# Reordered and finer loads, and waits per head, in the prologue of a fused two-layer cross-attention kernel

### Which function is being tuned?

```python
def layer0(x, ctx, mask, Wq, bq, Wk, bk, Wv, bv, Wo, bo, gamma, beta):   # 16 heads of 64
    q = (x @ Wq + bq).reshape(B, 1024, 16, 64)
    k = (ctx @ Wk + bk).reshape(B, 77, 16, 64)
    v = (ctx @ Wv + bv).reshape(B, 77, 16, 64)
    scores = einsum('bqhd,bkhd->bhqk', q, k) / sqrt(64)
    p = softmax(where(mask, -inf, scores))
    x = x + einsum('bhqk,bkhd->bqhd', p, v).reshape(B, 1024, 1024) @ Wo + bo
    return layernorm(x) * gamma + beta

def layer1(x, enc, pad_mask, ...):                                       # enc is ctx again
    z, xBC, dt = split(rms(x, norm_w) @ in_proj_w)
    xBC = silu(causal_conv4(xBC)); dt = softplus(dt + dt_bias); A = -exp(A_log)
    h_t = h_(t-1) * exp(dt A) + (dt x_t) outer B_t;  y_t = h_t C_t + D_skip x_t
    x = x + rms(y * silu(z), gnorm_w) @ out_proj_w
    q, k, v = layernorm(x) @ Wq, enc @ Wk, enc @ Wv                      # 8 heads of 32
    return x + softmax(where(pad_mask, -1e9, q k^T / sqrt(32))) v @ Wo
```

### Which lines change?

Loads on SP's queue before: ctxT, Wk in four, WqT in two, xT and the mask of tile 0, rows, Wv, Wo, l1 (1 MB), in_proj, out_proj. After: ctxT, Wk in four, WqT in four, xT, Wv, the first half of l1 (layer 1's Wv and Wk), Wo, rows, in_proj, out_proj, the second half of l1 (Wo and Wq). The first tile's mask goes to ACT's queue. ACT runs a small copy early, which brings its table load with it. Wk's tile changes its layout in SBUF and in the host's arrangement, with the same 2 KB per partition in each load. In the first tile a group of scores waits only for the qk0 fills of its own heads. On ACT, the mask of tile 1 and the exponential of A_log come after the prologue's moves. Two of DVE's four moves into qk0 come after its second pass over the bias row, and ACT makes one move into qk0 instead of two before its own second pass. On DVE, the layer 1 mask rows come after the first tile's score shifts.

```diff
--- before.py
+++ after.py
@@ -141,6 +141,8 @@
...
 K_SPLIT = [(j, j + J0 // 4) for j in range(0, J0, J0 // 4)]
+K_LOADS = [(j, j + 2) for j in range(0, J0, 2)]
+Q_LOADS = 4
 J_SPLIT = [(0, J0 // 2), (J0 // 2, J0)]
...
@@ -388,6 +390,10 @@
...
                 sp.dma_start(xT[:, :, :], a["xT"][t]).then_inc(ld_xT, 16)
+                if t:
+                    load_mask(t)
+
+            def load_mask(t):
                 sp.wait_ge(mask_ready, t)
@@ -400,18 +406,20 @@
...
             sp.dma_start(ctxT[:, :, :], a["ctxT"]).then_inc(ld_ctx, 16)
-            for part in range(len(K_SPLIT)):
-                sp.dma_start(wk[:, part], a["Wk"][part]).then_inc(ld_wk[part], 16)
-            for part in range(2):
-                js = slice(part * J0 // 2, (part + 1) * J0 // 2)
+            sp.dma_start(wk[:, 0:2], a["Wk"][0]).then_inc(ld_wk[0], 16)
+            for part, (j0, j1) in enumerate(K_LOADS[1:], 1):
+                sp.dma_start(wk[:, j0:j1], a["Wk"][part]).then_inc(ld_wk[part], 16)
+            for part in range(Q_LOADS):
+                js = slice(part * J0 // Q_LOADS, (part + 1) * J0 // Q_LOADS)
                 sp.dma_start(wqT[:, js, :], a["WqT"][:, js, :]).then_inc(ld_wq[part], 16)
             load(0)
-            sp.dma_start(rv[:, :], a["rows"].partition_broadcast(P)).then_inc(ld_small, 16)
             sp.dma_start(wv[:, :, :], a["Wv"]).then_inc(ld_wv, 16)
+            sp.dma_start(wl1[:, 0:2], a["l1"][:, 0:2]).then_inc(ld_l1_kv, 16)
             sp.dma_start(wo[:, :, :], a["Wo"]).then_inc(ld_wo, 16)
-            sp.dma_start(wl1[:, :, :, :], a["l1"]).then_inc(ld_l1, 16)
+            sp.dma_start(rv[:, :], a["rows"].partition_broadcast(P)).then_inc(ld_rows, 16)
             sp.dma_start(w_in[:, :, :], a["in_proj"]).then_inc(ld_win, 16)
             sp.dma_start(w_out[:, :, :], a["out_proj"]).then_inc(ld_wout, 16)
+            sp.dma_start(wl1[:, 2:4], a["l1"][:, 2:4]).then_inc(ld_l1_qo, 16)
             for iterations in (FIRST, SECOND, REST, LAST):
@@ -551,7 +559,7 @@
...
             pool.tensor_scalar(w_in[:, :, 0:DI], w_in[:, :, 0:DI], 0.5, None, ALU.mult).then_inc(win_ready, 1)
-            pool.wait_ge(ld_small, 32)
+            pool.wait_ge(ld_rows, 16)
             pool.wait_ge(consts, 4)
@@ -580,7 +588,8 @@
...
             act.dma_start(cols[:, :], a["cols"]).then_inc(ld_cols, 16)
-            act.dma_start(mask1_w[:, :], a["mask1"].partition_broadcast(P)).then_inc(ld_small, 16)
+            act.dma_start(mask_w[:, :], a["maskT"][:, 0:P // 4]).then_inc(ld_mask, 16)
+            act.dma_start(mask1_w[:, :], a["mask1"].partition_broadcast(P)).then_inc(ld_mask1, 16)
 
@@ -752,7 +761,9 @@
...
 
-            half = (QK_FILL + VT_FILL) // 2
+            act.wait_ge(zeroed, 1)
+            act.copy(junk[:, 0:1], hn[:, 0:1])
+            half = QK_FILL + 2
             act.wait_ge(consts, 3)
@@ -769,8 +780,6 @@
...
                     moves((range(QK_FILL, half), range(half, VT_FILL))[part])
-            act.wait_ge(ld_small, 32)
-            act.activation(a_neg, a_neg, ACT.Exp).then_inc(aneg_exp, 1)
 
@@ -778,9 +787,12 @@
...
             whole_only = {x_move, gate_tanh, xn_move, u_square, s1_exps, u_move, seg_exps, p1_move, x2_square}
-            run_steps(FIRST, steps, whole_only, carried_only)
+            run_steps(FIRST, [s for s in steps if s[0] is not mask], whole_only, carried_only)
             act.wait_ge(consts, 2)
             moves(range(VT_FILL, QK1_FILL))
+            mask(1)
+            act.wait_ge(ld_rows, 16)
+            act.activation(a_neg, a_neg, ACT.Exp).then_inc(aneg_exp, 1)
             early = steps.index((s0_exps_first, 0)) + 1
@@ -1060,18 +1072,9 @@
...
                                              ALU.mult, ALU.add).then_inc(bias_rest if part else pro_dve, 1)
-                if part == 0:
-                    moves(range(QK_FILL, VT_FILL))
-
-
-            dve.wait_ge(ld_small, 32)
-            dve.tensor_scalar(keep1[:, :], mask1_u8, -1.0, 1.0, ALU.mult, ALU.add)
-            for r, part in enumerate(bf16_parts(MASKED1, 3)):
-                dve.tensor_scalar(mrow1[32 * r:32 * r + 1, :, :],
-                                  mask1_u8[32 * r:32 * r + 1, :].unsqueeze(1).to_broadcast([1, H1, SK]),
-                                  part, None, ALU.mult)
-            dve.wait_ge(aneg_exp, 1)
-            dve.tensor_scalar(a_neg, a_neg, -1.0, -1e30, ALU.mult, ALU.max).then_inc(prep, 1)
+                moves((range(QK_FILL, QK_FILL + 3), range(QK_FILL + 3, VT_FILL))[part])
+
+
 
@@ -1080,6 +1083,13 @@
...
             s0_shift_rest(0)
+            dve.wait_ge(ld_mask1, 16)
+            dve.tensor_scalar(keep1[:, :], mask1_u8, -1.0, 1.0, ALU.mult, ALU.add)
+            for r, part in enumerate(bf16_parts(MASKED1, 3)):
+                e = dve.tensor_scalar(mrow1[32 * r:32 * r + 1, :, :],
+                                  mask1_u8[32 * r:32 * r + 1, :].unsqueeze(1).to_broadcast([1, H1, SK]),
+                                  part, None, ALU.mult)
+            e.then_inc(prep, 1)
             dve.wait_ge(zeroed, 3)
@@ -1089,6 +1099,7 @@
...
 
+            dve.wait_ge(prep, 4)
             dve.wait_ge(pro_mm, KT1_FILL + 1)
@@ -1100,6 +1111,9 @@
...
             s0_shift_rest(1)
+            dve.wait_ge(ld_rows, 16)
+            dve.wait_ge(aneg_exp, 1)
+            dve.tensor_scalar(a_neg, a_neg, -1.0, -1e30, ALU.mult, ALU.max).then_inc(prep, 1)
             run_steps(SECOND, [s for s in steps if s[0] not in (s0_shift_first, s0_shift_rest)], whole_only, {next_state})
@@ -1145,11 +1159,14 @@
...
 
-            def project(first, w, splits):
+            def project(first, w, splits, loads=()):
 
...
                     for j in range(j0, j1):
+                        for part, load in enumerate(loads):
+                            if load[0] == j:
+                                pe.wait_ge(ld_wk[part], 16)
                         for k in range(KD):
@@ -1185,10 +1202,11 @@
...
                             j, c = divmod(n - QK1_FILL, KD)
+                            pe.wait_ge(ld_l1_qo, 16)
                             pe.matmul(fill_bank(n)[:, 0:4 * SK], wl1[:, 3, j, c * P:(c + 1) * P], kz1[:, j, :],
...
                         else:
-                            join_values(VO1_FILL, KT1, vz1, wl1[:, 1], VZ1_STEP, [2 * (n - VO1_FILL)], late_mm)
+                            join_values(VO1_FILL, KT1, vz1, wl1[:, 2], VZ1_STEP, [2 * (n - VO1_FILL)], late_mm)
 
@@ -1206,6 +1224,9 @@
...
                         pe.wait_ge(gm_ready, full(t - 3))
+                    if t == 0:
+                        for n in {QK_FILL + (h1 - 1) // 2 - 1, QK_FILL + (h1 - 1) // 2}:
+                            moved(n)
                     for k in range(KD):
@@ -1431,9 +1452,7 @@
...
             pe.wait_ge(ld_ctx, 16)
-            for part, split in enumerate(K_SPLIT):
-                pe.wait_ge(ld_wk[part], 16)
-                project(KT_FILL + part, lambda k, j: wk[:, j // 2, k, j % 2 * P:(j % 2 + 1) * P], [split])
+            project(KT_FILL, lambda k, j: wk[:, j, k, :], K_SPLIT, K_LOADS)
             pe.wait_ge(prep, 2)
@@ -1442,20 +1461,17 @@
...
             for j in range(J0):
-                if j % (J0 // 2) == 0:
-                    pe.wait_ge(ld_wq[j // (J0 // 2)], 16)
+                if j % (J0 // Q_LOADS) == 0:
+                    pe.wait_ge(ld_wq[j // (J0 // Q_LOADS)], 16)
                 join_queries(QK_FILL + j, wqT[:, j, :], kz0[:, j, :])
-            for n in (VT_FILL - 2, VT_FILL - 1):
-                moved(n)
             pe.wait_ge(prep, 3)
...
             run_steps(FIRST, steps, whole_only, carried_only)
-            pe.wait_ge(prep, 4)
 
...
             project(VT_FILL, lambda k, j: wv[:, k, j * P:(j + 1) * P], J_SPLIT)
-            pe.wait_ge(ld_l1, 16)
-            project(KT1_FILL, lambda k, j: wl1[:, 2, k, j * P:(j + 1) * P], [(0, KD)])
+            pe.wait_ge(ld_l1_kv, 16)
+            project(KT1_FILL, lambda k, j: wl1[:, 1, k, j * P:(j + 1) * P], [(0, KD)])
             project(VT1_FILL, lambda k, j: wl1[:, 0, k, j * P:(j + 1) * P], [(0, KD)])
@@ -1470,6 +1486,7 @@
...
             run_steps(SECOND, steps[early:], whole_only, carried_only)
+            pe.wait_ge(prep, 5)
             middle = [(late_fill_second, 0), (late_fill_first, 0), (scores0, 0), (turn_hn, 2), (add_state, 4),
...
```

More of the change, by code:

```diff
@@ L187, in sem @@
             return ctx.enter_context(nc.semaphore(name))
-        wk, wv = sb("wk", [P, len(K_SPLIT), KD, H0 * DH0 // len(K_SPLIT)]), sb("wv", [P, KD, H0 * DH0])
+        wk, wv = sb("wk", [P, J0, KD, P]), sb("wv", [P, KD, H0 * DH0])
         wqT, wo = sb("wqT", [P, J0, D]), sb("wo", [P, J0, D])
@@ L252, in build @@
         h, gm = sb("h", [P, FULL, D]), sb("gm", [P, FULL, P])
-        gz = wk[:, :, :, :].rearrange("p f k n -> p f (k n)")
+        gz = wk[:, :, :, :].rearrange("p (f j) k n -> p f (j k n)", f=FULL)
         y = wv[:, :, :].rearrange("p k (f n) -> p (k f) n", n=DI)
@@ L281, in build @@
         ld_cols = sem("ld_cols")
```

(8 more changed lines are left out.)

### What did one profiled run look like?

How to read it: one execution, slowest core, us unless ns; L and a number is a source line. 1 busy time by engine, 2 the same in 40 slices (tenths; PEclk the granted TensorE clock), 3 DMA queues, 4 the chain that set the end, 5 groups by cost and what they waited for, 6 DMA issues and landing times.

```text
span 223.6 us, 3751 instructions; the slowest of 8 cores (221.9 to 223.6 us)
## 1 busy us (share of the span) xinstructions
PE 212.9 (95%) x1143; PEld 164.6 (74%) x1143; DVE 176.6 (79%) x430; ACT 120.8 (54%) x343; POOL 70.7 (32%) x137
## 2 busy tenths in 40 slices
PE   7998999999999999999999999989999997999984
PEld 6885887676968859859768768867777774688763
DVE  6268785676999989978998889977957999757770
ACT  0067204425839497577588479476635954455421
POOL 8500031012112041131241171178089264931100
DMA  2899950101102002002010000000000000000001
GB/s 65 232 224 310 348 239 3 31 18 25 25 3 49 1 0 52 1 7 46 0 33 15 10 18 0 0 23 3 1 0 3 1 0 0 3 0 23 0 26 47
DMA packets 5762, 10.55 MB, mean 47 GB/s; under 512 B 1520, under 2 KB 4208, under 8 KB 5232
## 3 DMA queue, kind: packets, MB, share of 16 engines
q1 hardware_dynamic: 5456, 10.27, 16.2%
q10 hardware_dynamic: 288, 0.04, 0.1%
HBM read 9.79 MB, written 0.52 MB: 46 GB/s over the span
## 4 chain that ended last, share of the span: by engine, by line
PE 66%; DMA 9%; DVE 9%; POOL 4%; issue 4%; ACT 3%; SPq 3%; DVEq 0%; POOLq 0%; ACTq 0%
PE ps L1227 18%; PE ps L1210 13%; DMA wl<-in_l 9%; PE ps L1248 7%; PE ps L1175 4%; PE ps L1220 4%; DVE xbc L982 3%; PE ps L1373 3%; PE ps L1310 2%; PE ps L1359 2%; PE ps L1214 2%; PE ps L1401 2%; PE ps L1269 2%; PE ps L1393 1%; PE ps L1319 1%
## 5 line engine op out<-in xcount | busy, mean ns | idle before, releaser
L1227 PE MATMUL ps<-vo,pT 128*128 128x256 f32 (+1 forms) x200 | 46.9, 381 | 1.6 <-ACT pT L594 1.6
L1227 PEld LDWEIGHTS ps<-vo,pT 128*128 128x128 f32 (+1 forms) x200 | 36.5, 190 | 6.9 <-issue 2.8
L1210 PE MATMUL ps<-qk,xT 128*128 128x462 f32 (+1 forms) x96 | 37.1, 508 | 0.6 <-DVE qk L1027 0.6
L982 DVE SCALAR_TENSOR_TENSOR xbc<-raw,cols,xbc 128x128 f32<-128x128 f32 x132 | 36.9, 347 | 0.4
L1210 PEld LDWEIGHTS ps<-qk,xT 128*128 128x128 f32 x96 | 18.0, 190 | 13.5 <-issue 10.8
L1248 PE MATMUL ps<-hnT,w_in 128*128 128x128 f32 x180 | 23.4, 280 | 0.0
L1248 PEld LDWEIGHTS ps<-hnT,w_in 128*128 128x128 f32 x180 | 21.3, 192 | 2.3 <-issue 2.0
L824 DVE TENSOR_REDUCE mx<-ps 128x6 f32<-128x462 f32 (+1 forms) x32 | 17.7, 553 | 3.7 <-PE ps L1214 3.2
L594 ACT COPY pT<-ps 128x512 f32<-128x512 f32 (+1 forms) x28 | 12.9, 492 | 14.1 <-PE ps L1220 14.1
L703 ACT ACTIVATE xbc<-raw,cols 128x128 f32<-128x128 f32 x44 | 18.7, 484 | 0.5
L588 ACT ACTIVATE sc<-sc 128x462 f32<-128x462 f32 (+1 forms) x24 | 12.5, 546 | 7.6 <-DVE sc L830 7.5
(11 more groups left out here) (174 smaller groups left out, 439.6 us busy)
## 6 DMA issues: line engine op xcount, KB each, us to landing
w_in<-in_in_proj SPq DMA_DIRECT2D x1, 1288.0 KB, 22.9
wk<-in_Wk SPq DMA_DIRECT2D x4, 256.0 KB, 7.1
wqT<-in_WqT SPq DMA_DIRECT2D x2, 512.0 KB, 10.5
xT<-in_xT SPq DMA_DIRECT2D x8, 128.0 KB, 2.0
wv<-in_Wv SPq DMA_DIRECT2D x1, 1024.0 KB, 15.6
wo<-in_Wo SPq DMA_DIRECT2D x1, 1024.0 KB, 18.7
wl<-in_l SPq DMA_DIRECT2D x1, 1024.0 KB, 20.4
xb<-in_x SPq DMA_DIRECT2D x8, 128.0 KB, 2.6
```

Source lines behind the costliest of these rows:

```text
L982: dve.scalar_tensor_tensor(x, raw[:, j, k - 1:k - 1 + P], cw[:, j, k - 1:k], x, ALU.mult, ALU.add).then_inc(done, 1)
L1210: pe.matmul(ps[g][:, 0:w], xT[:, k, :], qk0[:, k, h0 * SK:h0 * SK + w], start=(k == 0), stop=False)
L1227: m = pe.matmul(acc, pT[0:rows, k, :], vo[0:rows, k * D:(k + 1) * D], start=(k == 0), stop=(k == len(kts) - 1))
```

### How long did it take before?

| | before |
|---|---|
| time, median of 3 runs | 226.02 us (225.56 to 226.05) |
| the profiled execution's time | 225.4 us |
| its span, slowest core (core 0) | 223.6 us |
| spans of cores 0 to 7 | 223.6, 223.1, 221.9, 223.0, 223.2, 222.5, 222.7, 223.2 us |
| granted clock | 1.0 on all cores |
| PE busy | 212.9 us, 95% |
| DVE, ACT, POOL busy | 176.6, 120.8, 70.7 us |
| loads, slices 2 to 6 of 40 (5.6 us each) | 224 to 348 GB/s |

### What did the forecast say?

TensorE was taken to bound the kernel, busy for 95% of the span. The largest span falls from 223.6 to about 222.3 us; 226.02 - 1.3 gives 224.7, taken as 224.8 us for jitter, range 223.7 to 225.9 us.

### Did it help?

Change in run time: -1.1%.

| | before | after |
|---|---|---|
| time, median of 9 runs | 226.02 us (225.32 to 226.50) | 223.62 us (223.32 to 225.18) |
| ratio, 95% interval | | 0.9892 (0.9857 to 0.9927) |
| the profiled execution's time | 225.4 us | 223.61 us |
| its span, slowest core | 223.6 us (core 0) | 221.8 us (core 6) |
| spans of the eight cores | 221.9 to 223.6 us | 220.4 to 221.8 us |

The kernel is faster by 2.4 us, and the forecast was 1.2 us. Median times are of all runs of a kernel, while ratios, intervals and what is said of core spans over many runs leave out the slow runs, those with one half of the chip longer at a lower clock or with a time over 1.5% above the kernel's fastest.

The account below looks back on a forecast made before the run.

Parts of the forecast that it names:

- what was kept for jitter: Last step to the forecast time: 226.02 - 1.3 gives 224.7 us, taken as 224.8 us because some jitter remains.
- PE bounds the kernel: TensorE is busy for 95% of the span, so a microsecond lost in the prologue moves the end by about a microsecond.
- the table load takes 0.3 us away: Prologue: making ACT's table load of 1.28 us early removes TensorE's 0.3 us wait for the bias row.
- the scores' wait 0.6 us: Prologue: scores of one group waiting only for their own heads removes the 0.6 us wait for the last move into qk.
- the largest span falls from 223.6 to about 222.3 us: Core 0 gains 1.6 us, cores 1, 3 and 7 only 0.9 us (223.2 to 222.3), which sets the largest span.
- the span's gain of 1.3 us comes off the median of 226.02 us: The slowest core's fall from 223.6 to about 222.3 us is subtracted from the measured time: 226.02 - 1.3 gives 224.7 us.
- the half of l1 (layer 1's weights) ahead of Wo takes its 0.7 us away: Core 0's prologue: the first-needed half of l1, half as large and ahead of Wo, removes the 0.7 us wait.
- quarter loads shorten the wait for WqT: Core 4's prologue: it waited 1.0 us for WqT instead of the bias row; quarter loads should shorten that.
- DVE's added work leaves 0.8 us of slack: Mask rows (1.43 us) and keep1 (0.2 us) precede DVE's vz moves, ending near 27.8 us; TensorE wants them about 28.6 us.
- the way to no gain is PE, arriving earlier, waiting for a load: TensorE waits for WqT, Wv or the vz moves on one core; one microsecond there gives 225.8 us, with jitter 226.1.

### Why the forecast had the direction right and half the size

**The cause.** The gain of 2.4 us has two parts. About 1.5 us is saved on every core between the first WqT matmul and the first scores (5.70 to 4.19 us), by ACT's early table load and by scores that wait only for the qk0 moves of their own heads. With those engine changes undone and the new loads kept, the stretch took 5.70 us again and the kernel 225.2 us, 1.6 us more than the changed one. The rest, 0.6 to 0.9 us, comes from the new order and sizes of the loads: that same kernel took 225.2 us beside 225.8 us before, 0.996 (0.9931 to 0.9989). That the loads' part consists of waits that struck single cores in single executions, and with them the slowest core, is read from the core spans: 10 of 160 were above 224.2 us in the kernel before and none of 88 with the new loads alone. No profile holds one of those longest executions of the kernel before.

**The forecast missed by 1.2 us, and two of its steps make up nearly all of it.** The span of the slowest core fell by 1.8 us where 1.3 us was forecast, and 0.6 us more went that the forecast did not count, because it took the gain from one execution and subtracted it from a median. The last 0.1 us is what was kept for jitter.

**That PE bounds the kernel, and that what the prologue loses moves the end by as much.** Right. From the scores of tile 1 to the end every core took 185.9 to 186.1 us in both kernels.

**That the table load takes 0.3 us away, and the scores' wait 0.6 us.** This is the first step that failed. The mechanism was right and the size was off: the forecast priced a wait by its idle time. With the table load alone put back, the trace showed 0.44 us of idle and the stretch grew by 0.72 us; with the scores' wait and the old order of moves put back, it showed 0.64 us and grew by 0.80 us. The matmuls of this stretch overlap in the list: 32 of them take 4.36 us, so (4.36 - 0.29) / 31 = 0.131 us from start to start, while each is listed with 0.294 us. Idle time is counted from the listed end, so that 0.16 us of a wait is hidden behind the last matmul before it. That explains the second wait, 0.64 + 0.16 = 0.80 us. At the first, the 24 matmuls behind the wait took 3.42 us instead of 23 x 0.131 + 0.294 = 3.31 us, another 0.11 us, and 0.44 + 0.16 + 0.11 = 0.71 us. The Trainium skill, Perfetto Trace Analysis, section "Tensor Engine Instruction (MATMUL, LD_WEIGHTS)", says that the end time of a matmul in the profile is estimated from the instruction's size and a delay. The trace here shows that the listed end lies 0.16 us behind the next start; how it was arrived at no run here shows.

**That the largest span falls from 223.6 to about 222.3 us.** It fell to 221.8 us. The two waits were worth 1.51 us on a core and not the 0.9 us of the forecast (0.98 us before rounding), which is the main part of the difference. The agreement is not exact, since the spans also carry the end of the warm-up: the slowest core after began its first Wk matmul at 8.58 us, later than any core before (8.38 us).

**That the span's gain of 1.3 us comes off the median of 226.02 us.** This is the second step that failed. The gain was that of the slowest core in one execution, of 225.4 us. The median lay 0.6 us above, and that part went as well: the new kernel's profiled execution took 223.61 us and its median is 223.62 us. One profile does not show how often a load is late.

**That the half of l1 (layer 1's weights) ahead of Wo takes its 0.7 us away, and that quarter loads shorten the wait for WqT.** No core waited for either in the profiled execution after the change. That half of l1 had to go ahead of Wo was not needed: with l1 whole and behind Wo, and the other load changes kept, no core waited for it and the kernel took 223.94 us. With WqT in two loads again, the first mask and rows back, and the rest as changed, one core waited 1.43 us for WqT, and the kernel took 224.11 us.

**That DVE's added work leaves 0.8 us of slack.** Right in kind, a little smaller in size: DVE's moves of the values (vz) ended at 27.23 us where 27.8 was forecast, and PE wanted them at 27.85 us where 28.6 was forecast, so 0.6 us was left.

**That the way to no gain is PE, arriving earlier, waiting for a load.** It did not happen in the changed kernel's profile. The danger was real, but it lay at l1, which the forecast did not name here, and was priced too low, at 1 us. With all loads as before and only the engines changed, the kernel took 227.51 us, 1.0065 of before (1.0028 to 1.0103). On the slowest core of its profile PE stood idle for 2.24 us at l1, and then ran about 7 us at the 1.2 GHz clock. So the two halves of the change don't add up: the new loads are worth 0.6 us with the old engine order (225.8 to 225.2) and 3.9 us with the new one (227.5 to 223.6, from two sets of runs).

What stays open: which part of the load changes a future kernel should keep, since their times could not be told apart, and how much of the last 0.3 us between 0.6 and 0.9 is real, as the medians of the kernel before differ between sets of runs by up to 0.36 us (225.8 and 226.16). The waits may not all be gone either: in one of the nine runs of the changed kernel, of 225.18 us, one core had a span of 223.4 us and a mean clock of 0.992, which is what a core with a late load and a stretch at the low clock showed elsewhere.

### What carries over to other kernels?

Price a wait of PE by the starts of the matmuls around it, and not by the idle time in the list: here 0.44 us shown was 0.72 us, and 0.64 us shown was 0.80 us. When a change lets an engine arrive earlier at a load, look at when that load lands on every core and move it in the same step, since the same engine change alone made this kernel 1.7 us slower. Where eight cores share a metric of the slowest, compare the profiled execution with the median of the runs; a gap such as 225.4 against 226.02 us can be a sign of waits that this one profile doesn't hold.

### What did the runs show of the hardware?

- A late load costs more than its wait. After PE had stood idle for 2.24 us the granted clock fell from 1.00 to 0.50, and came back about 7 us later; two stages took 12.56 us instead of 9.17. After 2.01 and 1.17 us it fell too, after 0.90 and 1.04 us at the same place it did not, and after 1.43 us at another place in another run it stayed at 1.00. The Trainium skill, TensorE: Matmul & The Clock Gate, section "What's actually happening", says that the clock has two levels, 1.2 and 2.4 GHz, and that an idle engine goes to the lower one; the 0.50 here agrees.
- The ten warm-up matmuls (20 records of PE) start at 1.24 us on every core, but end up to 1.3 us apart. In one execution of the changed kernel the first Wk matmul began at 8.58 us on one core and at 7.30 us on another, without a wait between. The median record of the warm-up is listed with 0.631 us on the first and 0.379 us on the second, so the matmuls became quick later there; the granted clock in the profile reads 1.00 on both all the while, so that the clock is the reason is not shown. Once the waits for loads are gone, this is the main difference between the cores: 221.8 and 220.4 us.
- The loads of 1 MB that all eight cores make at once do not land at the same time. With all loads as before, l1 landed 17.4 us after its issue on the quickest core and 20.5 us on the slowest.
